# Moving a stage's preparation into the block before it: graph network on one core

### Which function is being tuned?

```python
h = relu(layernorm(x)); x = x + L0(h)          # 1250 nodes x 128, 21250 edges
h = relu(layernorm(x)); x = x + L1(h)          # attention, 4 heads
h = relu(layernorm(x))
for l in range(5):                             # "second stage" of the text
    h = gat_layer(h, src, dst, edge_attr_full, weights[l], ...)
    if l < 4: h = relu(h)
x = x + h
h = relu(layernorm(x))                         # the third norm
out = tanh(h @ W_in + b_in)                    # "last stage"
deg = clip(segment_sum(ones, dst), 1.0)
for _ in range(12):
    agg = segment_sum(out[src], dst) / deg
    diff = tanh(gelu(agg @ W1 + b1) @ W2 + b2)
    out = out + (diff - relu(clearance) * out) * 0.5
return x + out
```

### What does the change do?

The five weight loads of the last stage, its degree rows and the loop subtraction are made in the last layer of the second stage: the loads are issued ahead of the counts, the degree rows are made between the subtraction of the maxima and the clearing of PSUM, and the ten subtractions are put between the one-hot matrices from chunk 64 on. The residual sum and the third norm join that layer's block. The block that held the preparation is gone. Places in SBUF are given out anew for this; the diagonals have four buffers instead of two.

```diff
@@ -36,6 +36,7 @@
 GROUP = 4
 LANES = 8
 HOTS = 8
+LOOPS_OUT = 64
 STEP = 147
 PER_BANK = 3
 
@@ -217,6 +218,7 @@
         g.carry_in, g.carry_on, g.reset, g.unreal, g.logits, g.attr_part = carry_in, carry_on, reset, unreal, logits, attr_part
         g.w0, g.w1x, g.w2x, g.ew, g.attr_vec, g.bias1, g.ab1 = w0, w1x, w2x, ew, attr_vec, bias1, ab1
         g.floor2, g.cols, g.loop_term = floor2, cols, loop_term
+        g.deep_at = H0 + NCH * 2 * NB
         g.SLOTS, g.H0, g.deep, g.offsets = SLOTS, H0, deep, offsets
         g.nodes_d = table.rearrange("(t p) d -> p t d", p=P)
         g.chunk_rows = sorted_d[0:P * NCH].rearrange("(p c) k -> p c k", c=NCH)
@@ -228,15 +230,10 @@
         g.stage = Stage(nc)
         g.sem = g.stage.sem
         g.scan = hT[:]
-        for work in (constants, prologue, first_layer, block2, norm3, block3):
+        for work in (constants, prologue, first_layer, block2, block3):
             work(g)
             g.stage.end()
     return nc
-
-
-def norm3(g):
-    with g.nc.Block(name="n3") as block:
-        node_norm(g, "n3", block)
 
 
 def constants(g):
@@ -1343,6 +1340,25 @@
         yield slice(full, g.T), last[:, :, :, lo:hi], [1, rest]
 
 
+def steps_buffers(g):
+
+    a, T, D, NP, HID = g.a, g.T, g.D, g.NP, g.HID
+    late = Graph()
+    flat = g.arena[:, 0:2 * g.H0]
+    late.C = flat[:, 0:2 * T * NP].bitcast(F32).rearrange("p (t n) -> p t n", t=T)
+    lot = Lot(g.arena[:, 2 * T * NP:g.deep_at])
+    late.w_in, late.w1, late.w2 = lot.take([P, D]), lot.take([P, HID]), lot.take([P, 2, D])
+    late.b_in, late.b2 = lot.take([P, D]), lot.take([P, D])
+    late.keep = lot.take([P, 1])
+    late.rdeg = lot.take([P, T])
+    spare = g.attr_part[:].rearrange("p c q -> p (c q)")
+    late.rows = spare[:, 0:NP]
+    late.diag = spare[:, NP:NP + 4 * P].rearrange("p (k e) -> p k e", k=4)
+    late.loads = ((late.w_in, a["L3_gnn_W_in"]), (late.w1, a["L3_gnn_W1"]), (late.w2, a["L3_gnn_W2"].rearrange("(k p) o -> p k o", p=P)),
+                  (late.b_in, a["L3_gnn_b_in"].partition_broadcast(P)), (late.b2, a["L3_gnn_b2"].partition_broadcast(P)))
+    return late
+
+
 def attention(g, block, name, H, F, weights_, bias, logit_terms, loop_term, ahead=0, first=False, last_layer=False):
 
 
@@ -1363,6 +1379,9 @@
     names = ("folded", "scores", "rows", "rows_copied", "dve", "split", "looked", "masked", "logits", "edge_rows",
              "scan0", "row0", "carry0", "carry0_turned", "scan1", "row1", "carry1", "carry1_turned", "maxima", "max_turned",
              "shifted", "weights", "hots", "act_side", "summed", "reduced", "loops", "peaks")
+    if last_layer:
+        names += ("steps_loaded", "steps_dve", "steps_degrees", "steps_spread", "steps_rows")
+        late = steps_buffers(g)
     q = {n: g.sem(f"{name}_{n}") for n in names}
     got, before = g.got, list(g.gathered)
     stored = 16 * g.stores
@@ -1449,6 +1468,11 @@
 
         pe.wait_ge(q["shifted"], 1)
         pe.wait_ge(q["peaks"], 1)
+        if last_layer:
+            for t in range(T):
+                pe.wait_ge(q["steps_degrees"], t + 1)
+                pe.matmul(g.ps[:, t * P:(t + 1) * P], g.ones[:], late.diag[:, t % 4, :], start=True, stop=True).then_inc(q["steps_spread"], 1)
+            pe.wait_ge(q["steps_rows"], 3)
         for b in range(8):
             pe.matmul(bank[b], g.zerob[:, 0:P], g.zerob[:], start=True, stop=True, skip_group_check=True)
         last_at = (T - 1) // PER_BANK * 512 + (T - 1) % PER_BANK * STEP
@@ -1569,9 +1593,25 @@
             last = dve.tensor_tensor(hs, hs, bank[4 + b][:, 0:2 * NCH].rearrange("p (h c) -> p h c", h=2), ALU.subtract)
         last.then_inc(q["shifted"], 1)
 
+        if last_layer:
+            dve.wait_ge(q["shifted"], 1)
+            cl = Chain(dve, q["steps_dve"])
+            cl.step(dve.tensor_scalar(late.keep, g.cols[:, 5:6], 0.0, None, ALU.max))
+            cl.step(dve.tensor_scalar(late.keep, late.keep, -g.DT, 1.0, ALU.mult, ALU.add))
+            cl.step(dve.tensor_scalar(late.rdeg, g.degs[:], 1.0, None, ALU.max))
+            cl.step(dve.reciprocal(late.rdeg, late.rdeg))
+            for t in range(T):
+                if t >= 4:
+                    dve.wait_ge(q["steps_spread"], t - 3)
+                dve.tensor_scalar(late.diag[:, t % 4, :], g.ident[:], late.rdeg[:, t:t + 1], None, ALU.mult).then_inc(q["steps_degrees"], 1)
         dve.wait_ge(q["weights"], 1)
         for ch in range(CH):
             k = ch % HOTS
+            if last_layer and LOOPS_OUT <= ch < LOOPS_OUT + 4 * T and ch % 4 == 0:
+                t = (ch - LOOPS_OUT) // 4
+                dve.wait_ge(g.counts_back, 16)
+                at = late.C[:, t, t * P:(t + 1) * P]
+                dve.tensor_tensor(at, at, g.ident[:], ALU.subtract)
             if ch >= HOTS:
                 dve.wait_ge(q["summed"], ch - HOTS + 1)
             if raw:
@@ -1603,6 +1643,10 @@
         assert HG == 4
         act.copy(peaks.rearrange("p c h -> p h c"), bank[4][:, 0:H * NCH].rearrange("p (h c) -> p h c", h=H)).then_inc(q["peaks"], 1)
         act.activation(lg[:, :, 0:H], lg[:, :, 0:H], ACT.Exp).then_inc(q["weights"], 1)
+        if last_layer:
+            for p, e in halves(g):
+                act.wait_ge(q["steps_spread"], e // P)
+                act.copy(late.rows[:, p:e], g.ps[:, p:e]).then_inc(q["steps_rows"], 1)
         if raw:
             act.wait_ge(q["peaks"], 1)
             act.copy(ring[:, :, D + NA:STEP], peaks[:, 0:SLOTS, :]).then_inc(q["peaks"], 1)
@@ -1619,7 +1663,10 @@
     def _(sp):
         if last_layer:
             sp.wait_ge(q["shifted"], 1)
+            for into, name in late.loads:
+                sp.dma_start(into, name).then_inc(q["steps_loaded"], 16)
             sp.dma_start(g.arena[:, 0:2 * T * g.NP].bitcast(F32), g.counts_d).then_inc(g.counts_back, 16)
+            sp.wait_ge(q["steps_loaded"], 16 * len(late.loads))
 
     @block.gpsimd
     def _(pool):
@@ -2070,6 +2117,7 @@
             sp.wait_ge(q["h"], n + 1)
             sp.dma_start(g.nodes_d[:, p:e, :], g.h[:, p:e, :]).then_inc(g.stored, 16)
     g.layer_stores = len(trios) if l < L - 1 else 0
+    return q["h"], len(trios)
 
 
 def block2(g):
@@ -2077,78 +2125,31 @@
     nc, L = g.nc, g.L
     for l in range(1, L):
         with nc.Block(name=f"b2_{l}") as block:
-            graph_layer(g, block, l)
+            copied = graph_layer(g, block, l)
+            if l == L - 1:
+                added = g.sem("b2_added")
+                @block.vector
+                def _(dve):
+                    dve.wait_ge(*copied)
+                    dve.tensor_tensor(g.x[:], g.x[:], g.h[:], ALU.add).then_inc(added, 1)
+                    dve.wait_ge(added, 1)
+                node_norm(g, "n3", block)
         g.stage.end()
         g.stores += g.layer_stores
-    with nc.Block(name="b2_add") as block:
-        @block.vector
-        def _(dve):
-            dve.tensor_tensor(g.x[:], g.x[:], g.h[:], ALU.add)
 
 
 def block3(g):
 
     nc, a, T, D, NP, HID, DT = g.nc, g.a, g.T, g.D, g.NP, g.HID, g.DT
     bank = [g.ps[:, 512 * k:512 * k + 512] for k in range(8)]
-    flat = g.arena[:, 0:2 * g.H0]
-    C = flat[:, 0:2 * T * NP].bitcast(F32).rearrange("p (t n) -> p t n", t=T)
-    lot = Lot(flat[:, 2 * T * NP:])
-    w_in, w1, w2 = lot.take([P, D]), lot.take([P, HID]), lot.take([P, 2, D])
-    b_in, b2 = lot.take([P, D]), lot.take([P, D])
-    keep = lot.take([P, 1])
-    rdeg = lot.take([P, T])
+    late = steps_buffers(g)
+    C, w_in, w1, w2, b_in, b2, keep, rows = late.C, late.w_in, late.w1, late.w2, late.b_in, late.b2, late.keep, late.rows
+    lot = Lot(g.deep)
     aggT = lot.take([P, NP])
     tmp = lot.take([P, T, D])
     held = lot.take([P, T, D])
-    rows = lot.take([P, NP])
-    diag = lot.take([P, 2, P])
+    assert g.deep_at + lot.at // 2 <= 52224
     zT = g.wide.rearrange("p t f -> p (t f)").rearrange("p (k n) -> p k n", k=2)
-
-
-
-
-
-    names = ("loaded", "dve", "degrees", "spread", "rows")
-    q = {n: g.sem(f"b3_{n}") for n in names}
-    with nc.Block(name="b3_loads") as block:
-        @block.sync
-        def _(sp):
-            for dst, src in ((w_in, a["L3_gnn_W_in"]), (w1, a["L3_gnn_W1"]), (w2, a["L3_gnn_W2"].rearrange("(k p) o -> p k o", p=P)),
-                             (b_in, a["L3_gnn_b_in"].partition_broadcast(P)), (b2, a["L3_gnn_b2"].partition_broadcast(P))):
-                sp.dma_start(dst, src).then_inc(q["loaded"], 16)
-            sp.wait_ge(q["loaded"], 16 * 5)
-            sp.wait_ge(g.counts_back, 16)
-
-        @block.vector
-        def _(dve):
-            c = Chain(dve, q["dve"])
-
-            dve.wait_ge(g.counts_back, 16)
-            for t in range(T):
-                at = C[:, t, t * P:(t + 1) * P]
-                last = dve.tensor_tensor(at, at, g.ident[:], ALU.subtract)
-            c.step(last)
-            c.step(dve.tensor_scalar(keep, g.cols[:, 5:6], 0.0, None, ALU.max))
-            c.step(dve.tensor_scalar(keep, keep, -DT, 1.0, ALU.mult, ALU.add))
```

(19 more changed lines are left out.)

### What does the profiler show before the change?

The page is one execution under the profiler, slowest core; times in us unless marked ns, Lnnn a source line. Parts: engine busy times, 40 slices in busy tenths (PEclk is TensorE's granted clock), DMA queues, the critical chain, the costliest instruction groups (busy, mean ns, idle before and its releaser), DMA issues. The chain is left out here.

```text
span 2312.6 us, 38426 instructions
## 1 busy us (share of the span) xinstructions
PE 1798.5 (78%) x11116; PEld 1291.5 (56%) x11116; DVE 1447.3 (63%) x3985; ACT 455.1 (20%) x933; POOL 1231.0 (53%) x1248
## 2 busy tenths in 40 slices
PE   6566599877857797696687777787768777999998
PEld 3143366541246685685566655675558554666665
DVE  8978699388787994794469544974388443222222
ACT  0131143467743001000010002000200002222221
POOL 2777777750047774777657774777476760000000
PEclk9999999989978898798888887897779777999999
DMA  4000000030011121112111111122123110000000
GB/s 128 2 1 1 11 9 9 9 120 0 0 64 49 52 54 42 52 52 53 46 49 52 53 53 42 51 54 53 41 79 134 53 44 8 0 0 0 0 0 11
DMA packets 54462, 88.68 MB, mean 38 GB/s; under 512 B 24957, under 2 KB 39241, under 8 KB 53578
## 3 DMA queue, kind: packets, MB, share of 16 engines
q0 software_dynamic: 38848, 59.89, 10.1%
q1 hardware_dynamic: 15498, 27.28, 3.3%
HBM read 71.97 MB, written 15.05 MB: 38 GB/s over the span
## 5 line engine op out<-in xcount | busy, mean ns | idle before, releaser
L1632 POOL DMA_INDIRECT arena<-node_rows,idx x844 | 807.6, 957 | 330.7 <-issue 191.4
L1471 PE MATMUL ps<-arena,scratch 128*128 128x147 f32 x3520 | 618.7, 329 | 138.4 <-issue 82.6
L1471 PEld LDWEIGHTS ps<-arena,scratch 128*128 128x128 f32 x3520 | 532.2, 213 | 227.1 <-issue 222.3
L1579 DVE TENSOR_SCALAR scratch<-lane,rec,logits 128x128 f32<-128x128 f32 x1760 | 492.5, 369 | 239.3 <-PE ps L1471 232.2
L2171 PE MATMUL ps<-arena,h_sb 128*128 128x512 f32 (+1 forms) x720 | 256.1, 514 | 0.0
L508 POOL DMA_INDIRECT paired_edges<-attr_part,idx x167 | 173.8, 1040 | 87.7 <-issue 50.3
L694 POOL DMA_INDIRECT sorted_edges<-rec,idx x167 | 181.6, 1088 | 52.0 <-issue 50.6
L2171 PEld LDWEIGHTS ps<-arena,h_sb 128*128 128x128 f32 x720 | 136.3, 191 | 115.1 <-issue 114.9
L1425 PE MATMUL ps<-scratch,arena 128*128 128x80 bf16 x2700 | 146.7, 213 | 44.2 <-DVE scratch L1513 25.9
L1425 PEld LDWEIGHTS ps<-scratch,arena 128*128 x2700 | 131.2, 105 | 59.5 <-issue 53.4
L2257 DVE TENSOR_TENSOR arena<-ps,arena 128x512 f32<-128x512 f32 (+1 forms) x36 | 21.3, 593 | 227.3 <-PE ps L2171 227.3
(11 more groups left out here) (417 smaller groups left out, 2305.9 us busy)
## 6 DMA issues: line engine op xcount, KB each, us to landing
arena<-node_rows,idx POOLq DMA_INDIRECT x880
edge_counts<-arena SPq DMA_DIRECT2D x1, 6400.0 KB, 18.0
arena<-edge_counts SPq DMA_DIRECT2D x1, 6400.0 KB, 20.8
paired_edges<-attr_part,idx POOLq DMA_INDIRECT x167
sorted_edges<-rec,idx POOLq DMA_INDIRECT x167
node_rows<-h_sb SPq DMA_DIRECT2D x12, 192.0 KB, 2.0
sorted_edges<-rec SPq DMA_DIRECT2D x1, 1980.0 KB, 11.5
rec<-sorted_edges SPq DMA_DIRECT2D x1, 1980.0 KB, 7.7
```

Source lines behind the costliest of these rows:

```text
L1471: mm = pe.matmul(g.ps[:, bass.ds(at + hd * g.HEAD, STEP)], hot[:, c % HOTS, hd, :], ring[:, c % SLOTS, :], start=False, stop=True, skip_gr ...
L1579: last = dve.tensor_scalar(hot[:, k, hd, :], g.lane[:], g.rec[:, ch, R_DLO:R_DLO + 1], lg[:, ch, hd:hd + 1], ALU.is_equal, ALU.mult)
L1632: pool.indirect_dma_start(ring[:, ch % SLOTS, 0:D], None, g.table, bass.IndirectOffsetOnAxis(ap=g.idx[:, 0, ch:ch + 1], axis=0)).then_inc( ...
```

### How long did it take before?

| what | us |
|---|---|
| median of 3 runs | 2319.24 (2316.15 to 2319.86) |
| profiled execution, its own time | 2314.35 |
| its span | 2312.6 |
| last layer: first gather issued | 1668.14 |
| last layer: mean time of TensorE per 128 x 147 matmul pass, 1739.00 to 1758.39 | 18.35 for 143 passes, 4 a chunk |
| gathers issued from 1779 to 1899 | 94, busy 88.84, idle 0.30 before each |
| first sum of the third norm starts | 1921.79 |
| ten matmuls for the degree rows (20 passes) | 5.92, granted clock 0.50 |
| loop subtraction, ten operations | 2.11 |
| one turn of the last stage's loop | 29.65 |

### What did the forecast say?

The prediction took GpSimd's gathers to bound the last layer of the second stage, where the change acts. Its terms: 2319.2 us before, less 11.3 removed, plus 1 for the weight loads, gives 2309 us; range 2305.5 to 2312.5.

### Faster or slower?

About level: a run takes 0.40% less time than it did.

| | before | after |
|---|---|---|
| median, us | 2317.07 (2315.36 to 2319.86, 8 runs) | 2307.37 (2304.31 to 2311.60, 8 runs) |
| profiled execution, us | 2314.35 | 2307.41 |
| its span, us | 2312.6 | 2305.6 |

The ratio of after to before is 0.9960, with a 95% interval of 0.9951 to 0.9968: 9.3 us less, between 7.4 and 11.4 (ratio times 2317). In these eight runs the kernel before has a median of 2317.07, 2.2 us under the 2319.24 of the three runs that the forecast started from.

The account below looks back on a forecast made before the run.

Parts of the forecast that it names:

- the gathers, not TensorE, set the end of the layer: Last layer of the second stage: GpSimd's gathers, one per 1.25 us, bound it; TensorE catches up near 1774 us.
- the layer's end follow the last gather by some 3 us: End of the last layer of the second stage: it comes some 3 us after the last gather, issued at 1895.24 us.
- the degree rows at the layer's head cost nothing: Ahead of the clearing of PSUM: about 6 us more for TensorE, off the path, with some 45 us to catch up.
- the ten subtractions hide: Last layer of the second stage: VectorE's ten loop subtractions, 0.21 us each, fit in the slack and add no time.
- What is removed, 11.3 us: Last layer's last copy to last stage: about 0.8 before the residual sum, 0.25 after it, 10.2 after the norm go.
- The 0.25 us between the residual sum and the norm's first sum: Between the residual sum and the third norm's first operation: this gap of about 0.25 us was to go.
- the boundary that stays: Between the norm's last copy and the last stage's first matmul: one block boundary of about 0.7 us remains of 10.9.
- The term of 1 us for the weight loads: Last layer: five weight loads ahead of the counts stall the gathers 1 us longer, passed one to one to the end.
- The strongest way to the other side: Last layer: small packets of the weight loads hold the gathers up over 11 us more; time 2320 us or above.

### Why was the prediction right in sum, and where it missed?

The prediction was 2309.0 us, a change of 10.3 from 2319.2; measured were 2307.37, and a change of 9.3 (interval 7.4 to 11.4) by the ratio 0.9960. The main cause of the gain is that the last stage's preparation (five weight loads, ten subtractions, ten diagonals, ten matmuls and three copies) stood alone between the norm and the last stage, and now runs in the last layer of the second stage, whose end the gathers set. From the norm's last copy to the last stage's first matmul it was 10.93 us, 9.64 of them this work, and is 0.92. With that move alone the kernel took 0.9969 (0.9957 to 0.9980) of the time before; with only the residual sum and the norm joined to the layer's block it took 0.9995 (0.9983 to 1.0006), no measurable gain.

- That the gathers, not TensorE, set the end of the layer: borne out. With the 6.4 MB of counts loaded a second time the gathers stalled 6.7 us more, first to last gather grew by 6.9 (5.5 against a second profile of the kernel after), and the time by 7.4 us by the ratio, uncertain by some 4 to 5. One reading beside it was wrong: the prediction had the layer's end follow the last gather by some 3 us. What follows so soon is the end of TensorE's sums (1898.88 us, 3.6 after the gather's 1895.24); the layer's last copy ended 23.9 us after it, and 23.5 after the change. As this stretch hardly changes (23.4 to 24.7 us in all eight profiles), the sum did not suffer from it.
- That the degree rows at the layer's head cost nothing, with about 6 us more for TensorE ahead of the clearing of PSUM: borne out. The clearing started 5.5 us later and the sums 3.9. TensorE caught up with the gathers near 1774 us before, 106 us after the layer's first gather, as the prediction said, and in the kernel after near 1786, 114 us after it and as long before the last. With the rows made four times over the clearing started 15.3 us later than before and the sums 13.5, and the ratio was 0.9959.
- That the ten subtractions hide: borne out as far as the time shows; they take 0.29 us each (0.21 was forecast, as they had taken before) among the one-hot matrices from 1771 us on, and none waits for the counts.
- What is removed, 11.3 us, was too much: 10.88 by the profile. The 0.25 us between the residual sum and the norm's first sum did not go. In one block they are still there (0.30 before, 0.25 after), although the norm's further operations follow one another within 0.05 us; what makes this gap the runs do not show. And the boundary that stays takes 0.92 us instead of 0.7. With only the sum and the norm joined to the layer's block the boundary behind the norm also grew, from 0.65 to 0.89 us; with only the preparation moved it is 0.64. So of the 0.87 us that joining the blocks saves, a quarter of a microsecond is given back at the next boundary; why was not tried.
- The term of 1 us for the weight loads failed in its cause, and that its size met the 0.89 us by which the gathers took longer in the first pair of profiles is luck. Made eight times over the loads left the time as it was (ratio 0.9963), and added 0.13 us a set to the gathers by the profiles. Yet the gathers of the last layer took 228.0 to 229.4 us in the three profiles that have the change's loads and rows once, and 226.7 and 227.1 in the two without them, while the same stretch in the second, third and fourth layer of all eight profiles lies between 220.5 and 221.6. A part of this is scatter that the change cannot have made: in the profile with 229.4 us a single gather, ahead of all that was moved, took 1.90 us in place of 0.94. And the stalls behind the counts' load, less the usual 0.30 us each, sum to 7.7, 7.9 and 8.2 us in the three, and to 7.6 and 6.2 in the two. Something of the change may still cost the gathers 1 to 2 us. The runs show only that it does not grow with the weight loads, and not with the degree rows, by more than the scatter; what it is stays open.
- The strongest way to the other side, small packets that hold up the gathers for 11 us, did not come: 3.5 MB of them went by without a gather waiting. What the profile counts as packets are about 550 bytes in the weight loads (3.50 MB in 6392) and about 45 KB in the counts (6.55 MB in 144 by the DMA view of the kernel before, 1725 to 1760 us), and only behind the latter did the gathers stand. The Trainium skill says in "DMA: Bandwidth & Descriptors", section "Queues, rings and completion order", that each DMA engine takes turns between the queues that have work for it, one whole packet at a time. That would fit, if the profile's packets are the ones meant there, but no run shows the turns. The counts also come faster (6.4 MB in 20.8 us against 3.5 MB in 40), and no run tells the size of the packets from the rate.

### What carries over to other kernels?

Preparation for the next stage costs little or nothing where the stage before is bound by an engine or queue that the preparation hardly uses: look for the wait that ends last there, and add work to the others, even to a TensorE that is busy for 78% of the span, if it has time left to catch up in that stage. Merging blocks without moving work brings little: two boundaries of 0.85 and 0.30 us gave 0.62 us here. A load beside a running gather is to be priced by a stall measured for a load of its own kind: here seven further sets of weight loads, 3.1 MB in small packets at a slow rate, cost about 1 us, no more than the scatter, and 6.4 MB in large ones about 7.

### What did the runs show of the hardware?

- The counts' load (20.8 us before, 21.1 after) lets through one gather in 4 us instead of one in 1.25: three or four gathers stall, 6 to 9 us in sum, in each of the eight profiles, and again for the second load.
- The start of the last layer, 1668 us into the kernel and in code that was the same in all eight profiles, lay anywhere between 1664.9 and 1675.0 us. In two profiles of the kernel after it was 1671.6 and 1668.0. So the spans of one profile each cannot price a change of 10 us (they gave 7.0 here); the stretch from last copy to last stage repeats to 0.01 us in the five profiles that have the whole change (14.09 or 14.10).
- TensorE's granted clock was 0.50, its level of 1.2 GHz, when the last stage began, in the kernel before and in the first profile of the kernel after (20 passes in 4.61 us). In the second profile of the kernel after it rose during these passes (0.63 on the mean, 3.81 us), and the last stage was 1.1 us shorter (367.28 against 368.42). With only the sum and the norm joined to the layer's block it was 1.00, that is 2.4 GHz, from the first pass, the 20 passes took 2.47 us, and the last stage was 2.2 us shorter (366.30 against 368.47), although TensorE had done the same ten matmuls ahead of it as in the kernel before, also in 5.92 us with idle gaps of a quarter of a microsecond. As one kernel alone shows both 4.61 and 3.81 us, the 2.2 us are not shown to come from the edit.
